# Reordering three engines' steps in a fused clustering and 1x1-convolution kernel

## The edit

It changes the order inside the steps of three engines.

- SyncE: in a step, the load stands ahead of the store.
- VectorE, full steps: before, the order was `x_lo` of the block before, mask, blends, `y_lo`, maximum, differences, search. Now it is blends, mask, `y_lo`, maximum, differences, `x_lo` of this block, search.
- An image's first differences, taken at the end of step 1 before, are taken at the start of step 2, and so are their squares and alpha on ScalarE (in step 2, ahead of the image copies). In step 2 `y_lo` stands ahead of the blends.
- ScalarE's schedule has two groups of an image written out instead of one.

```diff
         def pairs(b, j, u):
-            return tail(b, j, u) and live(b, j, u, BLEND) and not entry(b, j, u)
+            return live(b, j, u, BLEND) and (tail(b, j, u) and not entry(b, j, u) or first_of(b, j, u, 2))
+        def first_of(b, j, u, n):
+            return live(b, j, u, 0) and isinstance(j, int) and j == 0 and u == n
...
 # SyncE: this block now stands behind the load
-                if live(b, j, u, 0) and live(b, j, u, STORE + 2):
-                    if isinstance(j, int) and j * U + u < U + 2:
-                        store(b - 2, GROUPS - 2 + (j * U + u + 2) // U, (u + 2) % U)
-                    else:
-                        store(b - 1, j - 2 + (u + 2) // U, (u + 2) % U)
...
 # ScalarE
-                halves = 2 if lag == BLEND else 1
+                halves = 2 if tail(b, j, u) else 1
...
-                    if live(b, j, u, DELTA):
+                    if live(b, j, u, DELTA) and not first_of(b, j, u, 1):
                         weigh(b, j, u, DELTA)
-            schedule(act, step)
+            schedule(act, step, apart=2)
...
 # VectorE
+            def image_rests(n, tile):
+                dve.wait_ge(s_hi, done(n + 1))
+                if not isinstance(n, int) or n >= 1:
+                    dve.wait_ge(s_sum, done(n - 1))
+                nc.vector.tensor_tensor(x_lo[:, :, :], tile, x_hi[:, :, 0:C].bitcast(FP32), ALU.subtract).then_inc(s_lo, 1)
...
+            def late(b, j, u):
+                return pairs(b, j, u) or tail(b, j, u) and not entry(b, j, u)
...
-                if live(b, j, u, 1):
-                    dve.wait_ge(s_hi, done(i))
-                    if behind(b, j, u, 2):
-                        dve.wait_ge(s_sum, done(i - 2))
-                    nc.vector.tensor_tensor(x_lo[:, :, :], xt_of(*before(b, j, u)), x_hi[:, :, 0:C].bitcast(FP32),
-                                            ALU.subtract).then_inc(s_lo, 1)
+                if live(b, j, u, 1) and not taken(b, j, u):
+                    image_rests(i - 1, xt_of(*before(b, j, u)))
...
-                if live(b, j, u, CONV) and tail(b, j, u) and not entry(b, j, u):
+                if live(b, j, u, CONV) and late(b, j, u):
                     rests(b, j, u)
...
 # the blends now stand here, ahead of the mask
+                if live(b, j, u, BLEND):
...
                 if live(b, j, u, 0):
                     dve.wait_ge(s_found, done(i))
...
-                if live(b, j, u, CONV) and (live(b, j, u, 0) or entry(b, j, u)):
+                if live(b, j, u, CONV) and not late(b, j, u):
                     rests(b, j, u)
-
-                late = isinstance(j, int) and j == 0 and u == 1
                 if takes(b, j, u):
                     maximum(i + 1, sim_ps, True)
-                    if late:
-                        search(i + 1, sim_ps)
-                if live(b, j, u, 0) and live(b, j, u, DELTA):
+                if live(b, j, u, 0) and live(b, j, u, DELTA) and not first_of(b, j, u, 1):
                     differences(b, j, u, DELTA, delta_place(b, j, u))
-                if takes(b, j, u) and not late:
+                if takes(b, j, u):
+                    image_rests(i, xt_of(b, j, u))
                     search(i + 1, sim_ps)
```

More of the change, by code:

```diff
@@ L258, in pairs @@
         def pairs(b, j, u):
-            return tail(b, j, u) and live(b, j, u, BLEND) and not entry(b, j, u)
+            return live(b, j, u, BLEND) and (tail(b, j, u) and not entry(b, j, u) or first_of(b, j, u, 2))
+        def first_of(b, j, u, n):
+            return live(b, j, u, 0) and isinstance(j, int) and j == 0 and u == n
         def alpha_done(b, j, u, half):
             n = nth(b, j, u) - BLEND
-            return 2 * n - (TOTAL - DELTA) + half + 1 if pairs(b, j, u) else done(n)
+            return 2 * n - (TOTAL - DELTA) + half + 1 if tail(b, j, u) and pairs(b, j, u) else done(n)
         def before(b, j, u):
@@ L319, in step @@
                                  allow_slow_non_contiguous=True).then_inc(s_in, 16)
+                if live(b, j, u, 0) and live(b, j, u, STORE + 2):
+                    if isinstance(j, int) and j * U + u < U + 2:
+                        store(b - 2, GROUPS - 2 + (j * U + u + 2) // U, (u + 2) % U)
+                    else:
+                        store(b - 1, j - 2 + (u + 2) // U, (u + 2) % U)
                 if tail(b, j, u) and isinstance(j, int) and j == 0:
@@ L438, in step @@
                     n = i - STORE
-                    if behind(b, j, u, STORE + 2):
+                    if behind(b, j, u, STORE + 2) or not isinstance(j, int):
                         act.wait_ge(s_store[u % 2], landed((b * GROUPS + j) * 2 + u // 2 - STORE // 2 - 1))
@@ L582, in step @@
                     counts(b, j, u)
+                if live(b, j, u, 0) and not taken(b, j, u):
+                    maximum(i, sim_of(b, j, u), behind(b, j, u, 1))
+                    search(i, sim_of(b, j, u))
+                if live(b, j, u, BLEND):
+                    slot = (u + 2) % U
+                    dve.wait_ge(s_alpha, alpha_done(b, j, u, 0))
+                    place = kept(blend_place(b, j, u))
+                    for t in range(T):
+                        if t == T // 2 and tail(b, j, u) and pairs(b, j, u):
+                            dve.wait_ge(s_alpha, alpha_done(b, j, u, 1))
+                        if t == T // 2 and closes(b, j, u):
+                            counts(b, j, u)
+                        last = nc.vector.scalar_tensor_tensor(blend[:, slot, t], blend[:, slot, t], alpha[:, u % 2, t:t + 1],
+                                                              place[:, t], ALU.mult, ALU.add)
+                    last.then_inc(s_y, 1)
                 if live(b, j, u, 0):
-                    if not taken(b, j, u):
-                        maximum(i, sim_of(b, j, u), behind(b, j, u, 1))
-                        search(i, sim_of(b, j, u))
                     dve.wait_ge(s_found, done(i))
```

## The program it belongs to

```python
sim = einsum('bchw,nc->bnhw', l2_normalize(features), l2_normalize(centroids))
idx = argmax(sim, axis=1)
mask = one_hot(idx, N, axis=1)
sum_x = einsum('bnhw,bchw->bnc', mask, features)
cent = sum_x / maximum(sum(mask, axis=(2, 3))[:, :, None], 1.0)
delta = einsum('bnhw,bnc->bchw', mask, cent) - features
alpha = exp(-mean(square(delta), axis=1, keepdims=True))
x = features + alpha * delta
out = relu(einsum('bchw,oc->bohw', x, fc_w[:, :, 0, 0]) + fc_b)
```

## The kernel as it stood

| what | number |
|---|---|
| time, median of three | 3947.82 us |
| the profiled execution: its time, its span | 3944.09, 3941.5 us |
| TensorE, VectorE, ScalarE, GpSimd busy | 96%, 90%, 80%, 58% |
| mean granted clock of TensorE | 0.989 |
| DMA, mean over the span | 204 GB/s |
| centre of one image to the centre of the next | 241.9 us (first at 130.2, sixteenth at 3758.5) |
| a full step on TensorE (x transposes at 1305.44, then 1312.68) | 7.24 us |
| four index searches (L556), 1303.31 to 1304.27 | 0.96 us |
| SyncE issues a store (L296), then a load (L315) | at 1306.76 and 1307.40 us |
| load, issue to landing, median | 5.0 us |

### Its profile

One profiled execution on the slowest core, in us unless ns is written; L12 is line 12 of the kernel. 1 busy time (PEld: TensorE's weight loads), 2 busy tenths in 40 slices (PEclk: granted clock), 3 DMA queues, 4 the chain that ended last, 5 costly groups with the idle time before them and its releaser, 6 DMA issues.

```text
span 3941.5 us, 95636 instructions
## 1 busy us (share of the span) xinstructions
PE 3795.6 (96%) x26742; PEld 3338.6 (85%) x26742; DVE 3527.9 (90%) x9299; ACT 3153.3 (80%) x8258; POOL 2285.9 (58%) x2539
## 2 busy tenths in 40 slices
PE   9899999999999999999999999999999999999988
PEld 9888888888888888888888888888888888888866
DVE  7798998989989899898998989989898899989987
ACT  5687887878878788787887878878787888878888
POOL 0465665556656566566656565566665666656654
PEclk9999999999999999999999999999999999999999
DMA  5566666666666666666666666666666666666654
GB/s 150 153 215 193 215 214 202 209 201 215 215 198 214 198 215 215 200 216 203 213 205 211 208 206 210 201 215 212 204 209 202 213 209 208 213 201 217 216 175 161
DMA packets 376736, 803.35 MB, mean 204 GB/s; under 512 B 49200, under 2 KB 49792, under 8 KB 376704
## 3 DMA queue, kind: packets, MB, share of 16 engines
q1 hardware_dynamic: 279168, 537.28, 42.8%
q0 software_dynamic: 97536, 265.68, 20.4%
HBM read 533.02 MB, written 269.75 MB: 204 GB/s over the span
## 4 chain that ended last, share of the span: by engine, by line
PE 63%; DMA 14%; ACT 7%; issue 5%; DVE 4%; SPq 1%; POOL 1%; ACTq 1%; DVEq 0%; POOLq 0%
PE conv_ps L775 15%; PE sim_bank L670 14%; DMA stage<-in_x_dram 10%; PE sum_bank L647 10%; PE xt_ps L743 9%; PE conv_ps L780 7%; PE yt_ps L716 7%; ACT square L419 4%; DVE blend L524 2%; ACT result L444 2%; DMA blend<-centre_table,rows 2%; DMA centre_table<-centre 1%; SPq L296 1%; POOL blend L389 1%; DVE x_lo L572 1%
## 5 line engine op out<-in xcount | busy, mean ns | idle before, releaser
L389 POOL DMA_INDIRECT blend<-centre_table,rows x1923 | 2032.9, 1057 | 618.5 <-issue 594.2
L670 PE MATMUL sim_bank<-class_t,stage 128*128 128x80 f32 x7792 | 1205.2, 257 | 0.5 <-DVE class_t L509 0.5
L670 PEld LDWEIGHTS sim_bank<-class_t,stage 128*128 128x128 f32 x7792 | 1189.7, 194 | 0.7 <-DVE class_t L509 0.7
L419 ACT ACTIVATE square<-blend 128x256 bf16<-128x256 f32 x2048 | 827.8, 405 | 450.0 <-DVE blend L524 449.8
L604 DVE SCALAR_TENSOR_TENSOR blend<-blend,alpha,image 128x256 f32<-128x256 f32 x2048 | 859.2, 480 | 22.7 <-ACT alpha L424 22.4
L775 PE MATMUL conv_ps<-y_hi,w_hi 128*128 128x512 f32 x2048 | 851.7, 416 | 11.4 <-ACT y_hi L458 11.4
L775 PE MATMUL conv_ps<-y_hi,w_lo 128*128 128x512 f32 x2048 | 808.7, 395 | 0.0
L647 PE MATMUL sum_bank<-x_hi,mask 128*80 128x258 f32 x2048 | 677.0, 334 | 55.8 <-DMA stage<-in_x_dram 44.9
L444 ACT ACTIVATE result<-conv_ps,bias 128x512 f32<-128x512 f32 x1024 | 644.7, 681 | 58.9 <-issue 41.8
L542 DVE TENSOR_TENSOR y_lo<-yt_ps,y_hi 128x512 fp32r<-128x512 f32 x1024 | 657.3, 684 | 32.6 <-ACT y_hi L458 31.8
L480 ACT ACTIVATE x_hi<-xt_ps 128x1024 fp32r<-128x1024 f32 x495 | 512.9, 1036 | 183.2 <-PE sum_bank L647 182.4
(11 more groups left out here) (81 smaller groups left out, 3930.1 us busy)
## 6 DMA issues: line engine op xcount, KB each, us to landing
out_dram<-result SPq DMA_DIRECT2D x512, 512.0 KB, 3.6
stage<-in_x_dram SPq DMA_DIRECT2D x496, 512.0 KB, 5.0
blend<-centre_table,rows POOLq DMA_INDIRECT x1923
blend<-in_x_dram SPq DMA_DIRECT2D x16, 512.0 KB, 3.7
blend<-centre_table,index POOLq DMA_INDIRECT x93
centre_table<-centre POOLq DMA_DIRECT2D x16, 80.0 KB, 4.0
blend<-in_L_conv_fc_w_dram SPq DMA_DIRECT2D x1, 256.0 KB, 4.3
blend<-in_L_conv_centroids_dram SPq DMA_DIRECT2D x1, 80.0 KB, 2.0
```

The costliest lines, as they stand in the source:

```text
L389: pool.indirect_dma_start(blend[:, u, t, :], None, table, bass.IndirectOffsetOnAxis(place[:, t:t + 1], 0)).then_inc(s_gather[u], 16)
L419: nc.scalar.activation(square[:, t], blend[:, slot, t], ACT.Square, accum_out=distance[:, slot % 2, t:t + 1]).then_inc(s_dist, 1)
L670: return nc.tensor.matmul(tile[:, t, :], place[:, k, t * P:(t + 1) * P], class_t[:, k, :], start=(k == 0), stop=(k == KC - 1))
```

## Forecast, written ahead of the run

The prediction took TensorE, busy for 96% of the span, to set the pace. From 3948 us it took 77, 52 and 30 us to get 3789, and predicted 3790 us, range 3755 to 3850.

## Measured

Change in run time: -4.4%.

The kernel after takes 3770.07 us (median of four, 3766.82 to 3770.89) against 3945.07 us of the kernel before, run beside it (3938.28 to 3950.36): the ratio is 0.9556, 95% interval 0.9539 to 0.9573, so 175 us or 4.4% faster. The centres of two images now lie 230.2 us apart instead of 241.9 (first 130.3, sixteenth 3583.9). Fifteen times that difference of 11.65 us is 175 us: the first image, which has no blending beside it, and the tail without loads give nothing, and all of the gain lies in the images that overlap.

The account below looks back on a forecast made before the run.

Parts of the forecast that it names:

- The wait for `x_lo`: Full steps: x transposes no longer wait for x_lo; 0.17 us a step, some 450 steps, 77 us; at most 168.6 us.
- Loads issued earlier: Loads on SyncE issued some 0.6 us earlier; 30 us taken of 44.9 us of waits for them.
- The mask behind the blends: VectorE, full steps: the mask has most of a step of slack, so moving it costs nothing.
- The image change: First differences deferred: x transposes that started at 1370.21 come at about 1366.6; 3.5 us by 15 images, 52 us.
- The slower outcome that was feared: ScalarE or loads become the limit, each image change costs 3 us more, full steps gain nothing: 3995 us; slower 0.04.

## Afterwards

### Why the prediction was right in sum, and where its terms were off

The forecast was 3790 us (3755 to 3850), and 3770 us was measured. TensorE sets the pace, and it had two waits in the full steps. Removing them is the gain, and the larger of the two is the one that the forecast gave its smallest term.

The first is the wait for a load. SyncE, which issues in order, held each load back behind a store that waited for its result; one step in four then took 7.9 us on average instead of 7.23. With the load put ahead of the store alone, the old kernel fell from 3944.9 to 3877.5 us; with the store put back ahead of the load alone, the new kernel rose from 3770.1 to 3898.1 us.

The second is the wait for `x_lo`, which VectorE computed only after the index search. With `x_lo` ahead of the search that wait is gone and the plain full step (from the x transposes, those of the loaded block, to those of the next block) fell from 7.23 to 7.01 us. With these two operations alone exchanged back in the new kernel the time was 3886.6 us, 117 us longer, and the step 7.23 us. `x_lo` ahead of the search in the old kernel, without the load order, was not run by itself.

Term by term:

- **The wait for `x_lo`, forecast 77 us: right in mechanism, too small.** The forecast allowed 0.17 us a step: from the start of the y transposes (those of the blended block) to the start of the x transposes it was 1.03 us, and eight transposes flow in 0.86. That gap did close, to 0.87 us, but the x transposes also flowed on into the sums 0.06 us sooner (0.79 instead of 0.85), so the step gave 0.22 us. The idle time of the weight load that the forecast took for too large a measure, 0.24 us, was the nearer one. The exchange back cost 117 us, within the 168.6 us that the forecast had as its bound.
- **Loads issued earlier, forecast 30 us: the wait was there, its size was far off.** The forecast moved the load forward by the 0.6 us that separates the issue of the store from that of the load. But the store itself came late, since it waited for the result, and the load is rid of that wait too: at the worst place of a group it is issued 1.27 us behind its x transposes instead of 2.52. The forecast also took the 44.9 us listed as waits of the matmul for the load as the upper bound. The list of waits has another 81.6 us in 115 cases in which the weight load of the sums stands for nothing that the profile shows, and with the load order alone these fell to 15.8 us in 23 cases; so they were largely the same waits. The load order alone gave 67 us. The page of before had the hint in the chain of work that ended last, where DMA is 14% of the span, 10% of it loads of `stage`; after the change DMA is 3% and those loads are not among the items listed. Before, then after:

```profile
PE 63%; DMA 14%; ACT 7%; issue 5%; DVE 4%; SPq 1%; POOL 1%; ACTq 1%; DVEq 0%; POOLq 0%
PE 81%; issue 4%; DMA 3%; ACT 3%; DVE 2%; POOL 2%; ACTq 0%; DVEq 0%; POOLq 0%
```

- **The two belong together, which the forecast's sum did not say.** In the new kernel, stores put ahead of loads again cost 128 us, nearly twice what the order gave alone: in a shorter step the same late load is waited for longer. Without the load order, all other changes together gave 47 us (3944.9 to 3898.1); the order alone gave 67; both give 175 us, so about 61 us of the gain is had only with both.
- **The mask behind the blends, forecast to cost nothing: right.** All plain steps of the new kernel are 7.01 us, and none of them shows TensorE waiting for the mask.
- **The image change, forecast 52 us: wrong.** Deferring the first differences is worth 10 us: with them back in step 1 the new kernel took 3780.3 us (15 us in the part of the profiled executions where it acts). The forecast took the start of the x transposes of step 3, 3.5 us sooner, and carried that over as if all behind it stayed. From the first difference to those transposes it had 8.2 us, and 8.66 was measured at one change of image (11.78 before), so that piece was close. Between the new kernel and the same with the differences back, the start itself moved by only 2.1 us, counted from the image's first x transposes (25.3 against 27.3). And step 3, behind it, became 1.0 us longer (8.03 against 7.00): TensorE still idles, now for 2.0 to 3.4 us ahead of step 3, and in 8 of the 14 later images that step then runs partly at the lower clock and takes 8.6 us or more, in the other six 7.1. With the differences in step 1, step 3 was 7.00 in all of them and step 2 bore that cost. What is left is 1.0 us an image instead of 3.5. The new order also made ScalarE's loop longer, which the forecast left out; that cost next to nothing, as told below.
- **The slower outcome that was feared** (ScalarE or the loads becoming the limit, and 3 us more at each image change) did not come. By its own terms it is 3948 and 15 times 3, so 3993 us and not 3995. Beside TensorE, VectorE is the engine with the least to spare now, busy 6.9 us of a 7.01 us step. With the stores still ahead of the loads TensorE would have waited for loads more than before, 78.8 us in 105 cases against 44.9 in 75, but even so the kernel was faster than the old one.

That the sum came within 20 us was partly luck: two terms that were too small (77 and 30, where the two waits together gave some 165, the 175 less the 10) were made up for by one that was three to five times too large (52, against 10 to 15).

The stall on ScalarE (2.65 to 2.99 us at the first step of an image, which made that step on TensorE 7.94 us instead of 6.53) is shown to come from the length of its code: with two groups written out in one image only, the idle time before the first result is 0.50 us instead of 2.75 and the instruction queue moves 17 packets instead of 85. It comes in images 3 to 15, each entered by a jump back to the start of the loop over the images, and not in image 2, which runs into that loop from above. The Trainium skill, in "Runtime: NRT & Kernel Launch", section "Instruction fetch mechanics", says that a taken branch to code outside the two pages that an engine holds has to fetch it before going on; by that rule, the trace agrees. Yet removing the stall gave 2 us, within the spread (3767.9 against 3770.1 us). Of the 1.6 us an image that it saved, 0.6 went into a longer wait of TensorE in step 2, since the chain from the centre over its table to the gathers sets when the first difference can be taken, and 1.1 into a longer step 3, whose x transposes took 1.97 us, half speed, in 12 of the 14 later images.

On SyncE's order the Trainium skill, in "Perfetto Trace Analysis", section "DMA Optimizations", says that it may make sense to give input and output transfers to different engines where there are loops. Here one queue was kept and only its order changed; in the plain steps the issue of a load went from 1.95 to 2.5 us behind its x transposes to under 1.3. Whether a second engine would do better was not tried.

The clock in windows of 3 us at three changes of image of the new kernel, whose steps 3 took 8.65, 9.57 and 7.06 us (third column from the end is the granted clock; 1.00 is 2.4 GHz, 0.50 is 1.2 GHz, the values between are a change within the window):

```profile
845.00:848.00 3.00, 3.00 (x24) 2.99 (x22) 3.00 (x11) 2.97 (x9) 2.31 (x3) 0.72 0.57 112
848.00:851.00 3.00, 3.00 (x16) 2.77 (x16) 1.97 (x4) 1.75 (x2) 2.53 (x4) 0.71 0.96 345
...
1766.00:1769.00 3.00, 3.00 (x15) 3.00 (x16) 2.99 (x13) 2.97 (x10) 2.17 (x3) 0.50 0.30 87
1769.00:1772.00 3.00, 3.00 (x20) 3.00 (x19) 1.04 (x3) 1.05 (x2) 2.52 (x4) 0.61 0.91 196
...
1998.00:2001.00 3.00, 2.70 (x26) 2.69 (x27) 3.00 (x14) 2.97 (x10) 2.21 (x3) 1.00 0.43 102
```

What stays open: why the clock falls in some image changes of the new kernel and not in others with nearly the same idle time (2.82 us and a step of 7.06 in one, 2.84 us and 9.57 in another).

### What to carry to other kernels

In an engine that issues in order, ask of every wait what stands behind it: a load queued behind a store that waits for a result is as late as the result, and it costs more once the step has become shorter (128 us here instead of 67). Count what a wait costs by the spacing of the bottleneck engine's steps, not by one row of the list of waits, since an event can be split over two rows or be named differently in each. Where a long chain through memory sets the end, as at the change of image here, work that is let through ahead of it gains only what is not waited for again behind it; so compare whole stretches, up to where both orders run alike again, and not the start of one instruction.

### What the runs had that was not expected

- Writing out one more group of ScalarE's loop over the images put a stall of 2.65 to 2.99 us at the first step of 13 images; the instruction queue carried 85 packets (0.69 MB) instead of 17 (0.14 MB).
- With loads ahead of stores, the median store took 5.4 us from issue to landing instead of 3.6, and the median load 4.6 instead of 5.0. The longer stores cost nothing: the plain step stayed at 7.01 us.
- ScalarE stood 0.4 to 0.5 us for nothing that the profile shows about 100 times before, once in most groups of four steps. Behind it the result, the store and then the load were late (2.52 us after the x transposes instead of 1.95 to 2.15), at the place in the group behind which the long step follows.
